# Mamba layer plus mixture of experts on one core: the stage ahead of the scan by halves, and the last reload on two queues

## The edit

Ahead of the scan, blocks 0 and 3 of the convolution are done by token halves (512 columns), all semaphores of that stage count halves, and x_proj of block 3 and the dt row follow by halves. The in_proj of x block 3 comes ahead of that of z block 0, and those of z blocks 1 to 3 behind the dt row, with other PSUM banks. Silu of z block 1 moves behind the softplus; the first half of the x_proj rows is now copied by VectorE and the second by ScalarE. Five filler matmuls behind in_proj (with a semaphore that the zeroing waited for) are left out, the other filler goes from five to six and ahead of two waits, and the copy of C by tokens moves between the second and the third decay. The silu table is loaded ahead of the first tap. B is broadcast in four pieces and not six.

At the end, ranks 0 to 3 of each token tile are read on SyncE's queue and ranks 4 to 7 on ScalarE's; epsilon enters as the bias of the square root; the last token tile's scale, shift and residual are two VectorE operations and not one of ScalarE and one of GpSimd; and the result is stored per token tile and not in pairs. In the last expert tile one copy comes ahead of the computing of destinations.

```diff
-IN_ORDER = (0, 1, 2, 4, 3, 5, 6, 7)
-IN_SLOT = (2, 3, 0, 2, 1, 0, 3, 2)
-XP_BANK = 2
-B_PIECES = ((0, 1), (1, 2), (2, 4), (4, 8), (8, 12), (12, 16))
+IN_SLOT = (2, 3, 0, 2, 1, 1, 3, 2)
+XP_BANK = 7
+B_PIECES = ((0, 1), (1, 4), (4, 8), (8, 16))
...
-            for t in range(NT):
-                sp.dma_start(yall[:, t, :, :], yt[:, t, :, :]).then_inc(s_fl[t], 16)
+                sp.dma_start(yall[:, t, 0:LOW, :], yt[:, t, 0:LOW, :]).then_inc(s_fl[t], 16)
...
# TensorE
             for j in range(NQ - 1):
                 in_proj(j)
+            pe.wait_ge(s_conv, NH)
+            in_proj(3)
+            pe.wait_ge(s_conv, 2 * NH)
+            x_proj(0)
             pe.wait_ge(s_winl, 2)
             in_proj(NQ)
-            pe.wait_ge(s_conv, 1)
-            in_proj(3)
+            x_proj(1)
+            x_proj(2)
+            x_proj(3, [0])
+            x_proj(3, [1])
+
+            pe.wait_ge(s_sel, 32)
+            dt_row(0)
+            dt_row(1)
             pe.wait_ge(s_z, 1)
-            x_proj(0)
-            x_proj(1)
-            pe.wait_ge(s_conv, 3)
             in_proj(NQ + 1)
-            x_proj(2)
-            x_proj(3)
...
             in_proj(NQ + 2)
-            pe.wait_ge(s_conv, NQ)
+            pe.wait_ge(s_conv, NH * NQ)
             in_proj(NQ + 3)
...
-            keep_warm(WARM_SOFTPLUS, 0, xc[:, 0, 0:HALF], HALF).then_inc(s_warm, 1)
             c_turned()
+            keep_warm(WARM_SCAN, 6, xc[:, 0, 0:HALF], HALF)
             pe.wait_ge(s_z, NQ)
             pe.wait_ge(s_c3, 1)
-            keep_warm(WARM_SCAN, 6, xc[:, 0, 0:HALF], HALF)
...
# ScalarE
+            nc.scalar.preload_act_table_set("silu_and_others")
...
             first_tap(2)
-            silu_z(0)
             silu_xc(1)
             first_tap(3)
+            silu_z(0)
             silu_xc(2)
-            silu_xc(3)
-            silu_z(1)
-            act.wait_ge(s_xp[0], 1)
-            nc.scalar.copy(xs[:, 0:HALF], ps[0:NX, XP_BANK, :]).then_inc(s_xs[0], 1)
+            silu_xc_half(3, 0)
+            silu_xc_half(3, 1)
+            act.wait_ge(s_xp[1], 1)
+            nc.scalar.copy(xs[:, HALF:TOK], ps[HR:HR + NX, XP_BANK, :]).then_inc(s_xs[1], 1)
...
             softplus(0)
+            silu_z(1)
             silu_z(2)
             silu_z(3)
-            act.wait_ge(s_ctp, 1)
-            nc.scalar.copy(token_c[:], ...)
...
-            for u in range(3):
-                decay(u)
+            decay(0)
+            decay(1)
+            act.wait_ge(s_ctp, 1)
+            nc.scalar.copy(token_c[:], ...).then_inc(s_tc, 1)
+            decay(2)
...
+            for t in range(NT):
+                nc.scalar.dma_start(yall[:, t, LOW:TOPK, :], yt[:, t, LOW:TOPK, :]).then_inc(s_fm[t], 16)
...
# VectorE
+            conv(0, 0, 1)
+            conv(0, 1, 1)
+            conv(1, 0, NH)
+            conv(2, 0, NH)
+            conv(3, 0, 1)
+            conv(3, 1, 1)
+            dve.wait_ge(s_xp[0], 1)
+            nc.vector.tensor_copy(xs[:, 0:HALF], ps[0:NX, XP_BANK, :]).then_inc(s_xs[0], 1)
...
             dve.wait_ge(act_sp, 5)
-            dve.wait_ge(s_warm, 1)
             nc.vector.memset(... column 0 of the decay banks ...).then_inc(s_zero, 1)
...
+            def last_result():
+                t = NT - 1
+                dve.wait_ge(s_nmr, NT)
+                after(nc.vector.scalar_tensor_tensor(out=more[:, t, :], in0=x1[:, t, :], scalar=rstd[:, t:t + 1],
+                                                     in1=x_sb[:, t, :], op0=ALU.mult, op1=ALU.add))
+                nc.vector.tensor_scalar(more[:, t, :], more[:, t, :], nmr[:, t:t + 1], None, ALU.add).then_inc(s_lf, 1)
```

More of the change, by code:

```diff
@@ L70 @@
 NOWHERE = 2.0 ** 20
+LOW = TOPK // 2
 YROWS = TOK * TOPK
@@ L79 @@
 LOGIT_BANK = (ROUTER_BANK, 1)
-IN_ORDER = (0, 1, 2, 4, 3, 5, 6, 7)
-IN_SLOT = (2, 3, 0, 2, 1, 0, 3, 2)
-XP_BANK = 2
-B_PIECES = ((0, 1), (1, 2), (2, 4), (4, 8), (8, 12), (12, 16))
+IN_SLOT = (2, 3, 0, 2, 1, 1, 3, 2)
+XP_BANK = 7
+B_PIECES = ((0, 1), (1, 4), (4, 8), (8, 16))
 QUARTER = TOK // 4
-WARM_START, WARM_BETWEEN, WARM_IN_PROJ, WARM_SOFTPLUS, WARM_SCAN = 6, 8, 4, 5, 5
+WARM_START, WARM_BETWEEN, WARM_IN_PROJ, WARM_SCAN = 6, 8, 4, 6
 WARM_INDEX, WARM_STEP, WARM_TILES = 8, 2, 12
@@ L104 @@
 OFF_IOTA = OFF_LANE64 + 1
-NPAR = OFF_IOTA + 2
+OFF_EPS = OFF_IOTA + 2
+NPAR = OFF_EPS + 1
 UNITS = NS * NQ
@@ L304, in build @@
         s_winl = sem("w_in_low_ready")
[L305 to L308, removed]
+        s_inp = sem("in_proj_halves_done")
+        s_tap = sem("first_tap_halves_ready")
+        s_conv = sem("conv_halves_ready")
+        s_xc = sem("xc_halves_ready")
         s_z = sem("silu_z_ready")
@@ L319, in build @@
         s_cor = sem("softplus_correction_ready")
-        s_warm = sem("decay_banks_free")
+        s_tc = sem("token_c_ready")
         s_dt = sem("dt_ready")
@@ L394, in build @@
         s_yb = sem("tile_out_copied")
-        s_fl = [sem(f"expert_rows_loaded{t}") for t in range(NT)]
+        s_fl = [sem(f"low_ranks_loaded{t}") for t in range(NT)]
+        s_fm = [sem(f"high_ranks_loaded{t}") for t in range(NT)]
         s_fs = sem("half_of_rows_summed")
@@ L402, in build @@
         s_fin = sem("result_ready")
+        s_lf = sem("last_result_ready")
         block = ctx.enter_context(nc.Block())
@@ L435, in _ @@
                 if a == NS // 2:
-                    sp.wait_ge(s_inp, 2 * NQ)
+                    sp.wait_ge(s_inp, NH * 2 * NQ)
                 src = b_scratch[a:b, :].rearrange("(a n) t -> a n t", a=1).to_broadcast([P, b - a, TOK])
                 sp.dma_start(bbc[:, a:b, :], src).then_inc(s_bbc[k], 16)
-                if a == 2:
+                if a == 1:
                     sp.dma_start(xdt[:], b_scratch[NX - 1:NX, :].to_broadcast([P, TOK])).then_inc(s_xdt, 16)
@@ L482, in _ @@
             for t in range(NT):
-                sp.dma_start(yall[:, t, :, :], yt[:, t, :, :]).then_inc(s_fl[t], 16)
+                sp.dma_start(yall[:, t, 0:LOW, :], yt[:, t, 0:LOW, :]).then_inc(s_fl[t], 16)
             ot = out.rearrange("b s d -> (b s) d").rearrange("(t p) d -> p t d", p=P)
[L485 to L488, removed]
+            for t in range(NT - 1):
+                sp.wait_ge(s_fin, t + 1)
+                sp.dma_start(ot[:, t, :], x1[:, t, :]).then_inc(s_out, 16)
+            sp.wait_ge(s_lf, 1)
+            sp.dma_start(ot[:, NT - 1, :], more[:, NT - 1, :]).then_inc(s_out, 16)
+            sp.wait_ge(s_out, 16 * NT)
         @block.tensor
@@ L528, in in_proj, with x_proj @@
                                                   start=(k == 0 and n == 0), stop=(k == KD - 1 and n == 2))
[L529 to L533, removed]
+                    mm.then_inc(s_inp, 1)
+            def x_proj(j, halves=range(NH)):
+                for h in halves:
+                    pe.wait_ge(s_xc, NH * j + (h if j == NQ - 1 else 1) + 1)
                     mm = nc.tensor.matmul(ps[h * HR:h * HR + NX, XP_BANK, :], par[:, OFF_XP + j * NX:OFF_XP + (j + 1) * NX],
@@ L538, in x_proj, with dt_row @@
                         mm.then_inc(s_xp[h], 1)
+            def dt_row(h):
+                pe.wait_ge(s_xs[h], 1)
+                nc.tensor.matmul(ps[:, h, :], selrow, xs[:, h * HALF:(h + 1) * HALF], start=True, stop=True).then_inc(s_dtb, 1)
             pe.wait_ge(s_winh, 1)
@@ L925, in _, with silu_xc_half @@
             w_in_high(1)
+            nc.scalar.preload_act_table_set("silu_and_others")
             def first_tap(j):
                 slot = IN_SLOT[j]
[L930 to L935, removed]
-            def silu_xc(j):
-                act.wait_ge(s_conv, j + 1)
-                nc.scalar.activation(xc[:, j, :], cacc[:, j % 2, :], ACT.Silu).then_inc(s_xc, 1)
+                for h in range(NH):
+                    cols = slice(h * HALF, (h + 1) * HALF)
+                    act.wait_ge(s_inp, NH * j + h + 1)
+                    if j >= 2:
+                        act.wait_ge(s_xc, NH * (j - 1))
+                    nc.scalar.activation(cacc[:, j % 2, cols], ps[:, 2 * slot + h, :], ACT.Identity,
+                                         scale=par[:, OFF_CONV + j * KC + KC - 1:OFF_CONV + j * KC + KC],
+                                         bias=par[:, OFF_CB + j:OFF_CB + j + 1]).then_inc(s_tap, 1)
+            def silu_xc(j):
+                act.wait_ge(s_conv, NH * (j + 1))
+                nc.scalar.activation(xc[:, j, :], cacc[:, j % 2, :], ACT.Silu).then_inc(s_xc, NH)
+            def silu_xc_half(j, h):
+                cols = slice(h * HALF, (h + 1) * HALF)
+                act.wait_ge(s_conv, NH * j + h + 1)
+                nc.scalar.activation(xc[:, j, cols], cacc[:, j % 2, cols], ACT.Silu).then_inc(s_xc, 1)
             def silu_z(j):
-                act.wait_ge(s_inp, IN_ORDER.index(NQ + j) + 1)
+                act.wait_ge(s_inp, NH * (NQ + j + 1))
                 nc.scalar.activation(sz[:, j, :], pair(IN_SLOT[NQ + j]), ACT.Silu).then_inc(s_z, 1)
@@ L947, in softplus @@
```

(63 more changed lines are left out.)

## What the kernel has to compute

```python
xz = jnp.einsum('bld,ed->ble', xn, in_proj_w)
x_inner, z = jnp.split(xz, 2, axis=-1)
xc = _silu(causal depthwise conv of x_inner, 4 taps, + conv_b)
x_ssm = jnp.einsum('bld,ed->ble', xc, x_proj_w)      # 33 rows: 16 B, 16 C, 1 dt
dt = jax.nn.softplus(x_ssm[..., -1:] * dt_w[:, 0] + dt_b)
...
def step(h, inp):
    dA = jnp.exp(dt_t[..., None] * A)
    h = dA * h + (dt_t * u_t)[..., None] * B_t[:, None, :]
    y_t = jnp.sum(h * C_t[:, None, :], axis=-1) + D_param * u_t
...
y = y * _silu(z)
return jnp.einsum('ble,de->bld', y, out_proj_w) + residual
...
# expert layer: the sum of the 8 chosen experts' rows and a shared expert, then
x = x + _layernorm(expert sum + shared, axis=-1)
```

## Where the time went without the edit

| | us |
|---|---|
| median of 3 runs | 598.33 |
| lowest, highest | 597.01, 599.78 |
| the profiled execution's own time | 598.49 |
| span in the profile | 596.6 |
| TensorE busy | 536.0 (90%) |
| VectorE busy | 450.8 (76%) |
| GpSimd busy | 377.2 (63%) |
| ScalarE busy | 367.3 (62%) |
| chain of waits, last issue of the expert-row reload to its last landing | 564.65 to 585.66 (21.00) |
| last store of the output issued | 591.9 |
| mean granted TensorE clock | 0.977 of full speed |

### One profiled run, no edit

The page is one execution under the profiler, slowest core; times in us unless marked ns, Lnnn a source line. Parts: engine busy times, 40 slices in busy tenths (PEclk is TensorE's granted clock), DMA queues, the critical chain, the costliest instruction groups (busy, mean ns, idle before and its releaser), DMA issues.

```text
span 596.6 us, 10418 instructions
## 1 busy us (share of the span) xinstructions
PE 536.0 (90%) x3239; PEld 343.8 (58%) x3239; DVE 450.8 (76%) x901; ACT 367.3 (62%) x673; POOL 377.2 (63%) x279
## 2 busy tenths in 40 slices
PE   6988987899799899999999889999999999999393
PEld 5754765577567567576687435555545554555172
DVE  6787877999999999788773547677667776677274
ACT  3676986889887677306455546666666666666121
POOL 1907769999999997302102457777667767676333
PEclk9989898999999999999999989999999999999798
DMA  7039100000000000791171973233223323333392
GB/s 219 1 108 427 79 1 1 1 0 2 0 2 1 1 1 1 286 405 38 37 270 44 326 310 100 95 105 104 90 97 105 103 94 106 104 99 85 119 426 91
DMA packets 20782, 66.85 MB, mean 112 GB/s; under 512 B 5319, under 2 KB 8821, under 8 KB 19192
## 3 DMA queue, kind: packets, MB, share of 16 engines
q1 hardware_dynamic: 10952, 43.35, 19.0%
q0 software_dynamic: 7680, 21.51, 11.5%
q10 hardware_dynamic: 2096, 1.31, 0.7%
HBM read 55.27 MB, written 12.98 MB: 114 GB/s over the span
## 4 chain that ended last, share of the span: by engine, by line
PE 29%; POOL 22%; DVE 16%; issue 15%; DMA 10%; ACT 5%; SPq 1%; DVEq 0%; POOLq 0%; ACTq 0%
POOL dbu L1207 12%; PE ps L840 8%; PE ps L863 6%; DVE hs L1431 6%; DMA yall<-expert_rows 4%; POOL xg L1271 3%; DMA xg<-token_rows,gidx 3%; DVE cacc L1383 3%; DMA expert_rows<-yb,sidx 2%; PE ps L853 2%; POOL expert_rows L1278 2%; PE ps L691 2%; PE ps L496 2%; DVE hs L1437 2%; PE ps L733 2%
## 5 line engine op out<-in xcount | busy, mean ns | idle before, releaser
L1207 POOL TENSOR_TENSOR dbu<-dtu,bbc 128x1024 f32<-128x1024 f32 x63 | 147.9, 2372 | 24.8 <-DVE dtu L1447 18.2
L1431 DVE TENSOR_TENSOR_SCAN hs<-ps,dbu 128x1024 f32<-128x1024 f32 x64 | 143.6, 2274 | 10.6 <-issue 4.9
L1144 ACT COPY second<-wexp 128x1216 f32 x80 | 96.5, 1206 | 56.3 <-PE ps L863 56.2
L1278 POOL DMA_INDIRECT expert_rows<-yb,sidx x80 | 80.9, 1011 | 50.2 <-issue 28.8
L840 PE MATMUL ps<-wexp,xt 128*64 x320 | 109.2, 463 | 1.8 <-ACT xt L1130 1.2
L1271 POOL DMA_INDIRECT xg<-token_rows,gidx x80 | 78.9, 987 | 48.4 <-issue 19.5
L840 PE MATMUL ps<-second,xt 128*64 128x352 f32 x320 | 109.2, 463 | 0.0
L863 PE MATMUL ps<-wexp,hT 88*64 x320 | 86.5, 394 | 0.0
L863 PE MATMUL ps<-second,hT 88*64 88x256 f32 x320 | 86.5, 393 | 0.0
L1013 ACT ACTIVATE hct<-ps,token_c 128x128 f32<-128x128 f32 x248 | 67.5, 384 | 22.4 <-PE ps L604 22.3
L1004 ACT ACTIVATE ps<-dt,a_sb 128x1020 f32<-128x1020 f32 x64 | 71.7, 1145 | 12.3 <-DVE hs L1431 12.3
(11 more groups left out here) (220 smaller groups left out, 902.1 us busy)
## 6 DMA issues: line engine op xcount, KB each, us to landing
wexp<-w_exp SPq DMA_DIRECT2D x32, 608.0 KB, 10.6
yall<-expert_rows SPq DMA_DIRECT2D x8, 1024.0 KB, 11.6
bbc<-b_scratch SPq DMA_DIRECT2D x3, 2048.0 KB, 13.0
xg<-token_rows,gidx POOLq DMA_INDIRECT x80
expert_rows<-yb,sidx POOLq DMA_INDIRECT x80, 2.4
wraw<-w_shared SPq DMA_DIRECT2D x3, 384.0 KB, 3.6
x_sb<-x SPq DMA_DIRECT2D x2, 512.0 KB, 4.7
win<-w_in SPq DMA_DIRECT2D x2, 512.0 KB, 8.1
```

Of the source, the lines that this page charges most:

```text
L1144: nc.scalar.copy(second[:, j % WBUF, :], wexp[:, bass.ds(at, WE)]).then_inc(s_sec, 1)
L1207: nc.gpsimd.tensor_tensor(dbu[:, u % 4, :], dtu[:, u // NS % 2, :], bbc[:, u % NS, :], ALU.mult).then_inc(s_dbu, 1)
L1278: nc.gpsimd.indirect_dma_start(y_d, bass.IndirectOffsetOnAxis(sidx[:, j % YB:j % YB + 1], 0), yb[:, j % YB, :], None, bounds_check=YROWS - ...
L1431: nc.vector.tensor_tensor_scan(hs[:, u % 4, :], pair(u % 2), dbu[:, u % 4, :], 0.0, ALU.mult, ALU.add).then_inc(s_scan, 1)
```

## Forecast, written ahead of the run

The prediction took one dependent chain, not a busy engine, to bound the kernel ahead of the first scan. It summed 5.4 us there and 1.0 us at the end to 6.4 us less: 591.9 us, between 589.3 and 594.8.

## On the chip

Faster: a run takes 0.83% less time than it did.

| | before | after |
|---|---|---|
| median, us | 598.41 (4 executions) | 593.55 (4 executions) |
| lowest, highest | 597.01, 599.78 | 592.45, 593.64 |
| profiled execution's own time | 598.49 | 593.45 |
| span in the profile | 596.6 | 591.6 |
| mean granted TensorE clock, profiled execution | 0.977 | 0.976 |

The ratio is 0.9917 with a 95% interval of 0.9895 to 0.9940: 4.9 us less. The same program measured once more on another chip, ten executions against nineteen, gave 593.39 against 599.03 us, ratio 0.9918 (0.9893 to 0.9943).

What follows compares the result with a forecast made beforehand.

Steps and rivals of the forecast that it cites:

- The chain that it named: Ahead of the first scan: convolution, softplus on the dt row, then both possible starting engines waiting for TensorE's z blocks and filler.
- the way the gain is carried on: After the first scan: GpSimd, pacing later, waits 6.4 us for scans in early units, so an earlier scan moves it too.
- The start of the first scan: End of the stage ahead of the scan: near 48.8 us instead of 54.22, 5.4 us earlier.
- The filler: TensorE ahead of the first scan: with the filler matmuls gone, VectorE's 2.72 us wait before zeroing goes too.
- The convolution by halves: VectorE ahead of the scan: starts about 1.9 us earlier and ends near 32.5 us instead of 34.18.
- The softplus: On the dt row, ahead of the scan: starts near 36.4 us instead of 39.28, a gain of 2.9 us.
- The z blocks at the low clock: Risk behind the dt row: z blocks at low granted clock would give back 6 us before the first decay.
- The closing part: End of the kernel, behind the reload: fewer operations and a smaller last store, estimated at 1.0 us less.
- two residual additions (1.41 us): Behind the reload: these and one ScalarE step give way to two VectorE operations.
- The two queues: Reload of 8 MB at the end: should still last 21 us; as a risk, smaller pieces lose 2 to 3 us.

## Looking back

### Why the forecast held, and which of its steps did not

The forecast was 591.9 us (589.3 to 594.8), faster. The measured 593.55 us lies in the range; the gain was 4.9 us where 6.4 were summed. The chain that it named and the way the gain is carried on were right. The start of the first scan was forecast 5.4 us earlier and came 3.8 us earlier where the clock was high; the 1.6 us that lack are those of one step, the convolution, which ended 1.6 us later than forecast. The range was wide enough for that.

**The main cause.** The scan starts earlier, because filler matmuls no longer stand between the z blocks and the first decay and because the softplus starts about 1 us earlier. With the front of the change alone the kernel took 593.56 us against 598.74; with the closing part alone 598.22. In the traces the first scan starts at 54.22 us before, and at 50.44 and 50.42 us in two executions of the changed front. This is carried in full: the last scan unit starts at 242.1 us before and at 238.3 in the second trace of the whole change, the first expert tile at 322.9 and 319.1 us, the reload at 561.1 and 557.3 us, always 3.8 us apart. How the 3.8 us divide is read from the rows: the first scan starts 14.9 us behind the softplus before, 12.5 us behind it with the changed front alone and 12.1 in the second trace of the whole change, which gives 2.5 to 2.8 us for the filler and what goes with it (12.6 us and so 2.3 with nothing but the filler taken out of the kernel before), and the softplus itself comes 1.0 to 1.3 us earlier.

**The filler, forecast at 2.7 us.** Right in place. Taken out of the kernel before, alone, the zeroing came at 48.61 us instead of 50.98 and the first scan 2.0 us earlier; put back into the changed kernel, the scan came 2.4 us later than with the changed front alone, 14.8 us behind the softplus, and the kernel took 595.23 instead of 593.56 us. The chain of waits of the kernel before shows why: 4.29 us of filler stand between the last z block and the turning of C. But alone its removal moved the median from 599.03 to 597.71 us only, with an interval that holds no change at all. So that the filler cost time is shown by the rows and supported by the medians, and not shown by the removal alone.

**The convolution by halves, forecast to end 1.7 us earlier.** This step failed. It started 1.45 us earlier and ended at 34.12 instead of 34.18 us, because 18 instructions of the two lengths take 16.71 us and 12 whole ones 15.32. The forecast moved the start by 1.9 us and kept the length. The softplus therefore started at 38.26 us and not at 36.4 (39.28 before), and at 37.96 with the front alone; what is left, 1.0 to 1.3 us, comes from the shorter steps behind the convolution, and which of them (silu, x_proj and the dt row by halves, the table loaded earlier, the copies) was not tested. The forecast had the first scan 12.4 us behind the softplus, and at the high clock the traces have 12.1 to 12.5: behind the softplus it was right. With VectorE's convolution in whole blocks the scan started 0.5 us later than with halves, which is all that they are worth here.

**The first product on VectorE.** The forecast left the time from the zeroing to the first scan as it was, with the 3.04 us of this product in it. Two neighbours decide it by 40 ns: with the front alone GpSimd's product started at 46.88 and VectorE's at 46.90 us, and VectorE's took 3.41 us; in the second trace of the whole change VectorE started at 47.23 and GpSimd at 47.27 us, and VectorE's took 1.22 and GpSimd's 3.40. The Trainium skill, page "SBUF — State Buffer", section "Who interferes with whom", says that a VectorE instruction with two SBUF inputs and a GpSimd one that reads SBUF exclude each other, and that the order of issue decides who waits; the traces agree, 3.41 against 1.22 us. The short product was no gain, because the decay ended at 50.33 us in that same execution and the scan waited for it. The long one ended at 50.31 us, about 0.3 us behind the decay of its own execution. So the scan started at 50.42 or 50.44 us, by ScalarE's chain once and by VectorE's once.

**The z blocks at the low clock.** The forecast named this as the way to the other side and priced it at 6 us. It came, smaller and not always. In the first trace the granted clock was 0.58 from 36 to 44 us, the three z blocks took 11.2 us and the scan started at 52.95 us; in the second, with the same program, the clock was 1.00 there, the blocks took about 8.5 us and the scan started at 50.42. The two executions took 593.45 and 593.35 us. In the second the low clock came at 54 to 60 us instead (0.72), on the first turnings of h, and part of the lead was given back: first to last scan unit took 186.5 us in the first trace and 187.9 in the second. TensorE had stood 1.07 and 0.97 us between 30 and 36 us, before the clock fell in the first trace, but in the second trace it had stood as long and the clock did not fall there, so the gaps do not decide it alone. The Trainium skill, page "TensorE: Matmul & The Clock Gate", section "What's actually happening", has the clock at half or full rate by how busy TensorE has been; the two levels agree with 0.50 and 1.00 in the windows, the timing of the fall is not explained by anything run here.

**The closing part, forecast at 1.0 us.** About right in size, 0.8 us by the rows: from the start of the last matmul on the reloaded rows to the end of the span, 8.5 to 8.6 us in all traces with the new closing part and 9.3 to 9.4 in the three with the old. The forecast counted two residual additions (1.41 us) as gone; only the last tile's is, the one before it is still done on GpSimd. The two queues brought nothing: from the first issue of the reload to that matmul it took 26.2, 26.7 and 25.1 us in the three traces with one queue, and 25.6 to 26.3 in those with two. With the closing part alone the median moved 0.5 us, inside its interval.

**What stays open.** The rows explain 3.8 us ahead of the scan and 0.8 at the end. The medians differ by 4.9 and 5.6 us on two chips, and a part goes with the clock. On the second of them the mean granted clock was 0.973 in the median before and 0.979 after. Of the executions there with a mean clock of 0.975 to 0.979, six of before took 596.75 to 598.00 us (median 597.6) and four of the change 593.10 to 596.66 (median 594.0), 3.6 us apart. So by this rough estimate, from so few executions, about 2 us of the 5.6 go with fewer or shorter stretches of low clock. The traces point the same way: ahead of 66 us the three with the old front have two such stretches each, the seven with the changed one have one or none. The old front's own start also moves with them: in the trace with the new closing part alone the first scan started at 55.40 and not 54.22 us. Whether the new order brings the difference, and by which part of it, is not shown. That the clock matters is seen with z block 1 computed earlier, in a gap of TensorE ahead of x_proj of block 2: the scan started as early as ever (50.84 us), but TensorE stood 3.09 us later on, the next matmuls ran at the low clock, and the kernel took 598.16 us.

### What to carry to other kernels

When an operation is cut in two so that the next stage can start sooner, add the cost of the cut to the stage: here 6 more instructions took back the 1.45 us by which the first had started earlier. Follow each engine's chain to the point where they meet, not only the one that waits longest in the old profile: the zeroing gained 4 us and the scan between 1.3 and 3.8, depending on when ScalarE got the last z block. When matmuls are moved within 20 us of a start that matters, look at the granted clock over the whole stretch in more than one execution, and at where TensorE will stand after the move.

### What the runs showed of the hardware

- Stretches of low clock recur at nearly the same place: around 350 and 560 us in all ten traces, and around 96 us in nine (not with the front of the change alone). The early ones move with the kernel and from execution to execution: two between 36 and 66 us in the three traces with the old front, one or none in the seven with the new. The whole change had its one at 36 to 44 us in one execution and at 56 to 60 in another; with the five filler matmuls put back there was none.
- The same VectorE product of 1024 columns took 1.22 us when it started 40 ns ahead of GpSimd's, and 3.40 or 3.41 us in the five traces in which it started 20 ns behind.
- Splitting a reload of 8 MB over two queues in pieces of half the size left its time as it was: 24.6 us from the first issue to the last landing in both.
- A VectorE operation from PSUM took 1.27 us on 1020 columns and 0.74 to 0.75 on 506 to 510, so cutting it in two cost about 0.2 us.
